# Ranking eight adjacency rows in the head or behind the second loop

**Profiler page.** The page is one execution under the profiler, slowest core; times in us unless marked ns, Lnnn a source line. Parts: engine busy times, 40 slices in busy tenths (PEclk is TensorE's granted clock), DMA queues, the critical chain, the costliest instruction groups (busy, mean ns, idle before and its releaser), DMA issues. The chain is left out here.

```text
span 1554.8 us, 21927 instructions
## 1 busy us (share of the span) xinstructions
PE 1406.5 (90%) x7355; PEld 697.8 (45%) x7355; DVE 1126.4 (72%) x2939; ACT 653.3 (42%) x948; POOL 600.1 (39%) x1320
## 2 busy tenths in 40 slices
PE   5888729999999998899999999999999999996586
PEld 3544314554455444344454454455544444443343
DVE  5665478888888882447999999998633576768695
ACT  4555324443443412377446755673246122222233
POOL 2323150443134300046266767665163232231881
PEclk9999869999999999899999999999999999998698
DMA  4733354444535231601302121213130433341661
GB/s 156 262 137 145 120 191 149 149 149 156 169 136 182 96 109 37 247 35 48 129 28 95 40 84 69 95 43 132 64 102 1 161 129 142 117 180 42 179 202 64
DMA packets 54569, 185.59 MB, mean 119 GB/s; under 512 B 7090, under 2 KB 7090, under 8 KB 41524
## 3 DMA queue, kind: packets, MB, share of 16 engines
q1 hardware_dynamic: 44948, 160.55, 29.1%
q0 software_dynamic: 3840, 12.98, 3.0%
q10 hardware_dynamic: 5664, 10.62, 1.8%
HBM read 136.29 MB, written 47.84 MB: 118 GB/s over the span
## 5 line engine op out<-in xcount | busy, mean ns | idle before, releaser
L171 PE MATMUL p_out_a<-xa,room 128*128 128x512 f16 x512 | 194.3, 380 | 1.6 <-ACT p_a L1728 1.6
L172 PE MATMUL p_out_a<-xa,room 128*128 128x512 f16 x512 | 194.3, 380 | 0.0
L173 PE MATMUL p_out_a<-xa,room 128*128 128x512 f16 x512 | 194.3, 379 | 0.0
L1152 DVE MAX8 p_cand<-p_below 128x8 f32<-128x64 f32 (+1 forms) x832 | 121.3, 224 | 2.8
L963 ACT ACTIVATE room<-p_logits,p_table 128x2048 f32<-128x2048 f32 x32 | 62.7, 1960 | 139.3 <-DVE p_table L1138 139.3
L986 POOL TENSOR_SCALAR p_table<-p_table 128x2 f32<-128x2 f32 x16 | 10.0, 624 | 277.2 <-ACT room L963 276.6
L171 PE MATMUL l_all<-room,panel 128*128 128x512 f16 x256 | 97.2, 380 | 2.6 <-PEq L96 2.6
L171 PE MATMUL p_out_r<-xv,panel 128*128 128x512 f16 x256 | 97.4, 380 | 0.0
L172 PE MATMUL p_out_r<-xv,panel 128*128 128x512 f16 x256 | 97.4, 380 | 0.0
L173 PE MATMUL p_out_r<-xv,panel 128*128 128x512 f16 x256 | 97.3, 380 | 0.0
L172 PE MATMUL l_all<-room,panel 128*128 128x512 f16 x256 | 97.2, 379 | 0.0
(11 more groups left out here) (395 smaller groups left out, 3550.8 us busy)
## 6 DMA issues: line engine op xcount, KB each, us to landing
panel<-panels SPq DMA_DIRECT2D x32, 1024.0 KB, 4.8
room<-in_adj SPq DMA_DIRECT2D x24, 1024.0 KB, 6.8
room<-in_adj_panels SPq DMA_DIRECT2D x16, 1024.0 KB, 6.5
panels<-panel SPq DMA_DIRECT2D x16, 1024.0 KB, 8.9
near<-in_adj SPq DMA_DIRECT2D x8, 1024.0 KB, 6.9
table<-l_row ACTq DMA_DIRECT2D x16, 264.0 KB, 2.1
n_x<-in_x SPq DMA_DIRECT2D x16, 256.0 KB, 5.5
hu<-n_hu SPq DMA_DIRECT2D x16, 256.0 KB, 2.2
```

The costliest lines, as they stand in the source:

```text
L171: pe.matmul(out, ah, bh, start=start and i == 0, stop=False)
L172: pe.matmul(out, ah, bl, start=False, stop=False)
L173: last = pe.matmul(out, al, bh, start=False, stop=stop and i == n - 1)
L1152: dve.max(self.cand[:, b, g], self.below[:, b, g * self.width:min(N, (g + 1) * self.width)])
```

**Timings so far.**

| what | number |
|---|---|
| time, median of 3 | 1558.04 us |
| profiled execution: time, span | 1557.02 us, 1554.8 us |
| busy: PE, DVE, ACT, POOL | 1406.5, 1126.4, 653.3, 600.1 us |
| mean granted clock of TensorE | 0.962 |
| head, 56 to 74 us: PE busy, granted clock | 14.12 of 18 us, 0.83 |
| head, 74 to 92 us | 14.12 of 18 us, 0.88 |
| head, 92 to 110 us | 14.75 of 18 us, 0.91 |
| head, 110 to 128 us | 16.58 of 18 us, 1.00 |
| head, 128 to 146 us | 14.13 of 18 us, 0.91 |
| one DVE pass over 2048 columns: weight split L1383, panel split L1421 | 2.27, 2.27 us |
| head, value product of a tile (12 matmuls): start of the first, end of the last | 83.25, 86.01 us |
| support products, 1160 to 1185 us: PE, DVE busy | 22.93, 10.69 of 25 us |
| support products, 1185 to 1215 us: PE, DVE busy | 27.41, 6.46 of 30 us |

**Task.**

```python
h = relu(layernorm(x)); x = x + L0(h, adj, ...)   # two steps: Xf = R @ Xf ; A = softmax(top-p(Q W2 K^T)) ; Xa = A @ Xa
h = relu(layernorm(x)); x = x + (adj @ (h @ weight) + bias)
h = relu(layernorm(x)); x = x + L2(h, rel_pair_index, ...)
h = relu(layernorm(x)); x = x + L3(h, adj, ...)   # scores + (1 - adj) * -65500, softmax over each row
```

**Change tried.**

`rank` leaves the head, with its row loads. In `stage_second` the eight even rows are loaded into memory that is free by then: two at a time into the first quarter of `room`, then four into `xb`. DVE ranks tiles 0 and 2 behind the first four moments, tile 4 before and tile 6 after the last `add_r`, and tiles 8, 10, 12 and 14 behind the splits 8, 10, 12 and 14 of the support products. ScalarE waits for four rankings before it writes the first support tile over `room`. (In `rank(i)` of the new code the tile is 2 * i.)

```diff
@@ stage_head @@
-        adj_row, row_head = area(3), sb("row_head", [P, 1])
...
-                    if t < T and b == 0:
-                        wait(sp, ranked, t // 2)
-                        sp.dma_start(adj_row[:, :], m.adj_rows[t]).then_inc(row_loaded, 16)
...
-                def rank(t):
-                    dve.wait_ge(row_loaded, 16 * (t // 2 + 1))
-                    dve.tensor_copy(row_head[:, :], adj_row[:, 0:1])
-                    dve.max(m.near_value[:, 8 * t:8 * t + 8], adj_row[:, :])
-                    dve.drain()
-                    dve.max_index(m.near_index[:, 8 * t:8 * t + 8], m.near_value[:, 8 * t:8 * t + 8], adj_row[:, :]).then_inc(ranked, 1)
...
-                    if t % 2:
-                        rank(t - 1)
@@ stage_second @@
+        adj_row = [room[:, i * N:(i + 1) * N] for i in range(2)] + [xb[:, 4 * i:4 * i + 4].rearrange("p t a n -> p (t a n)").bitcast(F32) for i in range(4)]
+        place = [0, 1, 0, 1, 2, 3, 4, 5]
+        row_head = sb("row_head", [P, 1])
+        row_loaded, ranked = [sem(f"row_loaded{i}") for i in range(G)], sem("ranked")
...
+                def load_row(i):
+                    sp.dma_start(adj_row[place[i]], m.adj_rows[2 * i]).then_inc(row_loaded[i], 16)
...
                 for p in range(1, G + 1):
                     t, l = 2 * p - 2, 2 * p - 4
+                    if p == G:
+                        sp.wait_ge(turned_e, 4 * (T - 2))
+                        load_row(0)
+                        load_row(1)
                     sp.wait_ge(r_ready, t + 1)
...
                         for i in range(4):
                             load_x1(i)
+                        for i in range(2):
+                            sp.wait_ge(ranked, i + 1)
+                            load_row(2 + i)
                     sp.wait_ge(r_ready, t + 2)
+                    if p == G:
+                        for i in range(4, G):
+                            load_row(i)
...
                 def high_s(i):
                     act.wait_ge(s_ready, i + 1)
+                    if order[i] == 0:
+                        act.wait_ge(ranked, 4)
...
+                def rank(i):
+                    row, t = adj_row[place[i]], 2 * i
+                    dve.wait_ge(row_loaded[i], 16)
+                    dve.tensor_copy(row_head[:, :], row[:, 0:1])
+                    dve.max(m.near_value[:, 8 * t:8 * t + 8], row)
+                    dve.drain()
+                    dve.max_index(m.near_index[:, 8 * t:8 * t + 8], m.near_value[:, 8 * t:8 * t + 8], row).then_inc(ranked, 1)
...
                 for i in range(4):
                     moments_of(i)
                 scales(0, 4)
+                rank(0)
+                rank(1)
                 add_r(T - 2)
...
                 scales(6, 4)
+                rank(2)
                 add_r(T - 1)
+                rank(3)
                 dve.drain()
                 add_a(T - 1)
                 for i in range(T):
                     low_s(i)
...
+                    if i >= 8 and i % 2 == 0:
+                        rank(i // 2)
```

More of the change, by code:

```diff
@@ L1270, in stage_head @@
         hu_stored = [sem(f"hu_stored{b}") for b in range(2)]
-        row_loaded, ranked = sem("row_loaded"), sem("ranked")
         w_loaded, w_high, w_low, w_stored = sem("w_loaded"), sem("w_high"), sem("w_low"), sem("w_stored")
```

**After the run.** New time over old: 0.9862, so faster.

The kernel after the change takes 1535.89 us, the median of four runs (1534.78 to 1536.62), against 1557.81 us before (1557.56 to 1558.05, four runs). The ratio is 0.9862 with a 95% interval of 0.9849 to 0.9874: 21.9 us less. The profiled execution after took 1536.62 us, 20.4 us less than the profiled one before; the marks further down account for these two executions and not for the medians.

A forecast was written before the change was run, and what follows sets the result against it. TensorE was taken to bound the head, at 7.08 us per row tile when nothing holds it, and the second loop. Sum: 1558 - 24 saved in the head + 6 lost behind the second loop = 1540 us, range 1531 to 1549.

The forecast's parts named there:

- The steps in which a pass of 2.27 us follows the ranking: In the head, odd tiles 5, 7, 9 and 13: these four must hold most of the 26.4 us lost there.
- its lower clock behind that wait: In head tiles 5, 7, 9 and 13: after weight loads stood 4.35 us, TensorE ran slower for some microseconds.
- A ranking alone: In the head, without a following pass: costs about 0.94 us, as TensorE works through the 2.8 us value product meanwhile.
- the 2.27 us pass alone: In the head's odd tiles, without the ranking: this VectorE pass ends before TensorE's value product does.
- The saving in the head: Moving the rankings out of the head saves 24 us; 2 to 3 us of the time over TensorE's pace stay.
- the 26.4 us of excess: In the head: 14 tiles take 125.6 us, 8.97 each, 26.4 us over TensorE's unheld pace of 7.08 per tile.
- The second loop: The loop itself is bound by TensorE and stays unchanged.
- Rankings 2 and 3: Before the attention product's last add, 9.4 us in 7.06 us idle: mean, last norm, first support split about 2.4 us later.
- Rankings 4 to 7: Between support splits, each taking two 2.35 us gaps: second bank's split about 1 us late, last split 3.7 us late.
- the 6 us: Behind the second loop: the total taken as lost there through the moved rankings.
- The strongest way to the other side: Head's excess hangs on ScalarE's chain and weight splits: 2 us saved, 7 lost behind, 1563 us; slower had chance 0.03.

**Why the prediction was right.**

The prediction gave 1540 us, with a range of 1531 to 1549, and faster; 1535.89 us was measured. The direction and the mechanism held. The terms were off by up to 3.6 us, partly against each other: 24 us were to be saved in the head and 6 lost again later, and the two traces show 27.6 and 7.3. That the number came so close is in part luck.

The main cause of the gain is VectorE's time in the head. A ranking of 4.6 us stood in VectorE's program ahead of the splits of q and k that TensorE needs for its next product. With the rankings left in the head but cut from 2048 to 128 columns, their loads whole, the kernel took 1529.54 us against 1556.77, and the head took 105.9 us from its first tile to its last instead of 133.6: the 27.7 us go with VectorE's work and not with the loads.

- The steps in which a pass of 2.27 us follows the ranking were said to hold most of it. Right: with only these four rankings short the kernel took 1532.81 us, 24.0 less. There the splits stood behind 6.9 us of VectorE's work (68.14 us less 61.21), and TensorE waited 3.9 us.
- TensorE was said to run on its lower clock behind that wait in each of these four steps. It did in three: its next product of twelve matmuls ran at 1.2 instead of 2.4 GHz (starts 0.43 instead of 0.216 us apart), 12 x 0.21 = 2.5 us more, and the tile took 13.7 us. In the third of the four it waited 3.89 us and kept the full clock, and the tile took 11.12 us. So the wait cost 4.0 us a tile, and the clock another 2.6 where it fell.
- A ranking alone was to cost 0.94 us a tile, as TensorE has the value product to work through meanwhile. Right: 0.95 us, in the kernel before as well as with the other four rankings cut short. And the 2.27 us pass alone was to end before the value product does. Right too: after the change it ended at 61.8 us in the tile where that product ran until 63.3, and TensorE had no wait.
- The saving in the head was put at 24 us, with 2 to 3 of the 26.4 us of excess staying. This is the step that missed most: 27.6 us went. Nothing stayed, as each tile fell to 7.08 us, those with a ranking alone too; and the excess had been counted over 14 tiles only, from the first ranking to the last, which leaves out the 0.95 us that the last ranking itself cost.
- The second loop was said to be unchanged, as TensorE bounds it. Right within 0.6 us: after is 27.6 us ahead at the end of the head and 27.1 at the end of that loop.
- Rankings 2 and 3, ahead of the last attention add, were to cost 2.4 us. They cost 0.95. The add itself did come 2.4 us later, but only the last of sixteen norms hangs on it, and ScalarE had other copies to do first: it stood only 1.11 us for the mean.
- Rankings 4 to 7, in the support products, were to cost 3.7 us at the last split. It came 4.0 us late. The gaps of 2.35 us between the splits hold their time in sum, but not in order: a ranking fills two gaps at once and the split between them waits (the one behind ranking 4 came 3.0 us late).
- The start of the tail was left out of the sum. 1.7 us are lost there, since TensorE falls to its lower clock; no term stood for this. It nearly makes up for the 1.45 us too many at rankings 2 and 3, so the 6 us were close to the 6.7 behind the loop partly by luck. With all rankings there cut to 128 columns the kernel took 1529.12 us, and 0.65 us of the 7.3 (with the 0.6 in the loops) were left: again VectorE's time, not the loads.
- The strongest way to the other side was that ScalarE's chain held the head, with 2 us saved and 1563 us in all. The traces refute it: ScalarE's weight splits are still there after the change and each tile takes 7.08 us.

The Trainium skill, "TensorE: Matmul & The Clock Gate", Part 1, What's actually happening, says that a gate lets through half of the clock's pulses or all of them, depending on how busy the array has lately been. These traces agree on the two levels (matmul starts 0.216 and 0.43 us apart) and on falls behind waits, though not behind each: one wait of 3.89 us out of four left the clock as it was.

**What to carry to other kernels.**

Idle time on a helper engine is worth something only in its place: 4.6 us of VectorE's work in front of a split that TensorE awaits cost 0.95 us, and with 2.27 us more behind it 4.0 us where the clock stayed and 6.6 us in the three of four tiles where it fell too, as the wait outlasts the product that covers it. Long work that nothing needs soon should be kept apart from other long work on its engine, and moved to a stretch where the bound engine does not wait for this one; the cost at its new place is read from the instruction that waits there, gap by gap, and not from the sum of the gaps. Four of the eight rankings held nearly all of the gain: with only those cut short, in their old places, the kernel before lost 24.0 us, and with all eight 27.2; whether parting rankings and passes by a step would do the same with whole rankings wasn't tried.

**What the runs showed that was not expected.**

How long TensorE idled did not alone say whether its clock would fall. In the head of the kernel before, it waited 3.88, 3.88, 3.89 and 3.87 us in the four long steps; it fell behind the first, the second and the fourth and kept its clock behind the third, and that tile was 2.6 us shorter. At the start of the tail it idled 2.59 us (before, and with the head's rankings cut short there) or 2.65 us (the changed kernel with all eight cut short) and kept its clock; with only rankings 4 to 7 cut short it idled 2.65 us and fell, 0.4 us after it had begun again, for 1.7 us of loss; with 4.46 us it fell in both kernels profiled (after, and with rankings 0 to 3 cut short). Each of these is one profiled execution, and executions of one kernel differ in this: of seven of the kernel before, run beside the experiments, four had a mean granted clock of 0.962 or 0.963 and spans of 1555.0 to 1555.7 us, three had 0.966 to 0.968 and spans of 1553.0 to 1554.0 us. What decides it wasn't tried.

So a small change ahead of such a gap is worth more or less than its own time. On the stretch from the end of the head to the tail's first add, rankings 0 to 3 cut to 128 columns took 0.4 us off the changed kernel, rankings 4 to 7 took 4.4 us, and all eight 6.6 us, 1.8 more than the two parts together: only there did the clock stay up at the start of the tail.
